# Cross-attention prologue: first keys chunk by chunk in four banks, one buffer per x tile, values reordered

**Trace summary.** The page is one execution under the profiler, slowest core; times in us unless marked ns, Lnnn a source line. Parts: engine busy times, 40 slices in busy tenths (PEclk is TensorE's granted clock), DMA queues, the critical chain, the costliest instruction groups (busy, mean ns, idle before and its releaser), DMA issues.

```text
span 844.8 us, 18445 instructions
## 1 busy us (share of the span) xinstructions
PE 811.8 (96%) x7414; PEld 643.9 (76%) x7414; DVE 419.1 (50%) x920; ACT 319.4 (38%) x676; POOL 363.3 (43%) x268
## 2 busy tenths in 40 slices
PE   5989899999999999999999999999997999999998
PEld 4867677777777777777787778877875778888886
DVE  5533444444444444445847366566586743635151
ACT  4213333333333333344335335264352343426140
POOL 2521744444444444436547334543364573344420
PEclk9999999999999999999999999999997999999999
DMA  8203111111111111122211010300101231243201
GB/s 282 75 4 92 48 48 47 47 47 47 47 47 47 47 47 47 47 81 87 93 49 51 16 35 2 100 26 26 50 2 50 74 117 59 100 149 101 100 1 50
DMA packets 21918, 52.42 MB, mean 62 GB/s; under 512 B 3057, under 2 KB 9329, under 8 KB 21745
## 3 DMA queue, kind: packets, MB, share of 16 engines
q1 hardware_dynamic: 21872, 51.79, 18.8%
HBM read 49.61 MB, written 2.16 MB: 61 GB/s over the span
## 4 chain that ended last, share of the span: by engine, by line
PE 86%; DVE 7%; DMA 2%; POOL 2%; issue 1%; ACT 1%; SPq 1%; POOLq 0%; DVEq 0%; ACTq 0%
PE proj L133 21%; PE proj L135 20%; PE proj L134 20%; PE quad L133 4%; PE quad L135 4%; PE quad L134 4%; PE quad L1489 2%; PE quad L1440 2%; PE quad L1553 2%; PE tr L1472 2%; PE quad L1472 2%; PE quad L1563 1%; DMA mask_raw<-in_mask 1%; PE tr L1517 1%; DMA res<-in_ctx_main 1%
## 5 line engine op out<-in xcount | busy, mean ns | idle before, releaser
L499 POOL TENSOR_TENSOR unit_lo<-raw,unit_hi 128x1024 fp32r<-128x1024 f32 x50 | 123.5, 2479 | 117.9 <-ACT unit_hi L720 117.3
L133 PE MATMUL proj<-unit_hi 128*128 128x512 f32 x384 | 158.1, 412 | 4.7 <-DVE unit_lo L1245 2.4
L135 PE MATMUL proj<-unit_hi,unit_lo 128*128 128x512 f32 x384 | 151.4, 394 | 0.0
L134 PE MATMUL proj<-unit_lo,unit_hi 128*128 128x512 f32 x384 | 151.0, 393 | 0.0
L133 PE MATMUL proj<-xt_s_hi,unit_hi 128*128 128x512 f32 x256 | 101.5, 396 | 2.9 <-DVE pr_t L1213 2.9
L134 PE MATMUL proj<-xt_s_lo,unit_hi 128*128 128x512 f32 x256 | 99.8, 390 | 0.0
L135 PE MATMUL proj<-xt_s_hi,unit_lo 128*128 128x512 f32 x256 | 99.6, 389 | 0.0
L133 PEld LDWEIGHTS proj<-unit_hi 128*128 128x128 f32 x384 | 72.8, 190 | 31.6 <-issue 14.8
L135 PEld LDWEIGHTS proj<-unit_hi,unit_lo 128*128 128x128 f32 x384 | 72.8, 190 | 16.2
L134 PEld LDWEIGHTS proj<-unit_lo,unit_hi 128*128 128x128 f32 x384 | 73.1, 190 | 13.4
L682 ACT ACTIVATE probs<-probs,exp_bias 128x257 f32<-128x257 f32 x128 | 63.5, 500 | 30.8 <-DVE exp_bias L988 30.8
(11 more groups left out here) (186 smaller groups left out, 1516.4 us busy)
## 6 DMA issues: line engine op xcount, KB each, us to landing
raw<-in_units SPq DMA_DIRECT2D x50, 512.0 KB, 3.7
res<-in_ctx_main SPq DMA_DIRECT2D x16, 768.0 KB, 4.4
x_raw<-in_x SPq DMA_DIRECT2D x8, 256.0 KB, 5.0
v_last_now<-vlast_scratch SPq DMA_DIRECT2D x64, 32.0 KB, 1.8
res<-in_x SPq DMA_DIRECT2D x2, 1024.0 KB, 6.1
out<-res SPq DMA_DIRECT2D x8, 256.0 KB, 3.4
mask_raw<-in_mask SPq DMA_DIRECT2D x16, 64.2 KB, 4.0
raw<-in_wq SPq DMA_DIRECT2D x1, 1024.0 KB, 9.7
```

The lines of the kernel that those rows point to most:

```text
L133: pe.matmul(out, left[0], right[0], start=first, stop=False)
L134: pe.matmul(out, left[0], right[1], start=False, stop=False)
L135: return pe.matmul(out, left[1], right[0], start=False, stop=last)
L499: pool.tensor_tensor(lo[:, at, :], unit_raw[v], hi[:, at, :].bitcast(F32), ALU.subtract).then_inc(unit_ready, 1)
```

**Starting point.**

| what | us or share |
| --- | --- |
| median of three runs | 844.7 |
| profiled execution, its own time | 846.56 |
| its span | 844.8 |
| TensorE busy | 811.8 (96%) |
| VectorE / GpSimd / ScalarE busy | 419.1 / 363.3 / 319.4 |
| mean granted TensorE clock | 0.988 |
| TensorE's share of the chain that ended last | 86% |

**Computes.**

```python
xn = layernorm(x)                            # (32, 32, 512)
q = (xn @ Wq).reshape(32, 32, 16, 32)        # 16 heads of 32
k = (ctx @ Wk).reshape(32, 257, 16, 32)      # ctx: (32, 257, 384)
v = (ctx @ Wv).reshape(32, 257, 16, 32)
s = einsum("bihd,bjhd->bhij", q, k) * 32 ** -0.5
x = x + einsum("bhij,bjhd->bihd", softmax(masked(s)), v).reshape(32, 32, 512) @ Wo
```

**Change tried.** The loads of the key weights and of the first pair's context alternate in chunks of 128 context features. Each chunk is split and multiplied at once for all four key blocks, which accumulate side by side in four banks (`first_key_bank`); `last_rows` comes after them. Each of the eight x tiles has its own buffer and is normed in place; the loads of tiles 4 to 7 wait for nothing. The last two transposes of x go to banks of `score_bank`. Value blocks 0 and 1 come before the first transposes, block 2 after them, block 3 after the queries of the first half; the 257th value row comes before the queries.

```diff
@@ -165,6 +165,8 @@
         score_bank = [quad[:, 0, :], quad[:, 1, :], *tr]
         out_bank = [quad[:, 2, :], quad[:, 3, :]]
         query_bank = [score_bank[0:2], out_bank]
+        first_key_bank = [*proj, *out_bank]
+        xt_bank = [*tr, *tr, *tr, *score_bank[0:2]]
         probs_bank = [tr, score_bank[0:2]]
 
         ident = sb("ident", [P, P])
@@ -216,8 +218,8 @@
             k_even = sb("k_even", [P, KC, 2, ROW], F32, cross)
             v_even = sb("v_even", [P, 2, 2, D], F32, cross)
             with ExitStack() as first:
-                x_raw = [sb(f"x_raw{i}", [P, D], F32, first) for i in range(HT)]
-                x_hat = [sb(f"x_hat{i}", [P, D], F32, first) for i in range(2)]
+                x_raw = [sb(f"x_raw{i}", [P, D], F32, first) for i in range(TILES)]
+            x_hat = x_raw
             k_all = [k_even, sb("k_odd", [P, KC, 2, ROW], F32, cross)]
             v_sb = [v_even, sb("v_odd", [P, 2, 2, D], F32, cross)]
             q_now = [sb(f"q_now{i}", [P, KC, 2, SEQ], F32, cross) for i in range(2)]
...
@@ -386,21 +389,20 @@
             sp.dma_start(last_raw[:], ctx_last).then_inc(last_in, 16)
             for c in range(CC):
                 sp.dma_start(wk_raw[:, c, :], wk[:, c, :]).then_inc(wk_in[c], 16)
-            load_pair(0, 0)
+                sp.dma_start(ctx_raw[0][:, c, :], ctx_main[0, :, c, :]).then_inc((ctx_in[0], *first_in)[c], 16)
             for t in range(2):
                 load_x(t)
             sp.dma_start(wv_raw, wv).then_inc(w_in[0], 16)
             for t in range(2, HT):
                 load_x(t)
             sp.dma_start(wq_raw, wq).then_inc(w_in[1], 16)
+            for t in range(HT, TILES):
+                load_x(t)
             load_mask(0, 0)
             load_mask(0, 1)
-            sp.wait_ge(w_lo, 4)
+            sp.wait_ge(w_lo, 6)
             load_pair(0, 1)
-            for t in range(HT, TILES):
-                sp.wait_ge(x_hat_ready, t - HT + 1)
-                load_x(t)
-            sp.wait_ge(w_lo, 6)
+            sp.wait_ge(w_lo, 8)
             for v in range(2):
                 load_unit(0, v)
 
...
@@ -696,7 +698,7 @@
                     for bank in range(2):
                         act.wait_ge(q_full[bank], 2)
                 at = slice((t % HT) * P, (t % HT) * P + P)
-                act.activation(x_t[0][:, :, at], tr[t % 2][:].rearrange("p (c n) -> p c n", c=KC), ACT.Copy
+                act.activation(x_t[0][:, :, at], xt_bank[t][:].rearrange("p (c n) -> p c n", c=KC), ACT.Copy
                                ).then_inc(xt_hi, 1)
 
             def copy_q(h, j):
@@ -802,25 +804,27 @@
             for c in range(CC):
                 act.wait_ge(wk_in[c], 16)
                 act.activation(wk_s[0][:, c, :], wk_raw[:, c, :], ACT.Copy).then_inc(w_hi, 1)
-            act.wait_ge(ctx_in[0], 16)
-            act.activation(ctx_s[0][0][:], ctx_raw[0][:], ACT.Copy).then_inc(first_hi, 1)
+                act.wait_ge((ctx_in[0], *first_in)[c], 16)
+                act.activation(ctx_s[0][0][:, c, :], ctx_raw[0][:, c, :], ACT.Copy).then_inc(w_hi, 1)
             high_w(0, wv_raw, wv_s[0])
-            copy_k(0, 0, 1)
+            copy_k(0, 0, 1, first_key_bank[1])
+            copy_k(0, 0, 3, first_key_bank[3])
             high_w(1, wq_raw, wq_s[0])
-            copy_k(0, 0, 3)
-            for t in range(HT):
-                high_xt(t)
+            copy_v(0, 0, 0)
+            high_xt(0)
+            high_xt(1)
             act.wait_ge(last_k_done, 1)
             last_key(0, 0)
-            copy_v(0, 0, 0)
+            high_xt(2)
+            high_xt(3)
+            act.wait_ge(last_v_full, 1)
+            act.activation(v_last.rearrange("p a (g d) -> p a g d", g=4), out_bank[0][0:NB, :].rearrange("p (g a d) -> p a g d", g=4, a=4), ACT.Copy
+                           ).then_inc(last_v_done, 1)
             copy_q(0, 1)
             copy_q(0, 3)
             for t in range(HT, TILES):
                 high_xt(t)
             copy_v(0, 0, 1)
-            act.wait_ge(last_v_full, 1)
-            act.activation(v_last.rearrange("p a (g d) -> p a g d", g=4), out_bank[0][0:NB, :].rearrange("p (g a d) -> p a g d", g=4, a=4), ACT.Copy
-                           ).then_inc(last_v_done, 1)
             copy_q(1, 1)
             copy_q(1, 3)
             act.wait_ge(vlast_out, 16)
...
@@ -994,23 +998,21 @@
                 dve.tensor_copy(probs_t[:, b, 1].rearrange("p g n -> p (g n)"), probs_bank[b][1][:]).then_inc(pt_done[1], 1)
 
             def norm_stats(t):
-                dve.wait_ge(x_in[t % HT], 16 * (t // HT) + 16)
-                chain.step(dve.bn_stats(stats[:], x_raw[t % HT][:]))
+                dve.wait_ge(x_in[t], 16)
+                chain.step(dve.bn_stats(stats[:], x_raw[t][:]))
                 chain.wait()
                 dve.bn_aggr(mean_var[:, t, :], stats[:]).then_inc(var_ready, 1)
                 dve.wait_ge(var_ready, t + 1)
 
             def norm_apply(t):
                 dve.wait_ge(rstd_ready, t + 1)
-                if t >= 2:
-                    dve.wait_ge(xt_full[t % 2], t // 2)
-                dve.tensor_scalar(x_hat[t % 2][:], x_raw[t % HT][:], mean_var[:, t, 0:1], rstd[:, t:t + 1],
+                dve.tensor_scalar(x_hat[t][:], x_raw[t][:], mean_var[:, t, 0:1], rstd[:, t:t + 1],
                                   ALU.subtract, ALU.mult).then_inc(x_hat_ready, 1)
 
             def low_xt(t):
                 dve.wait_ge(xt_hi, t + 1)
                 at = slice((t % HT) * P, (t % HT) * P + P)
-                dve.tensor_tensor(x_t[1][:, :, at], tr[t % 2][:].rearrange("p (c n) -> p c n", c=KC),
+                dve.tensor_tensor(x_t[1][:, :, at], xt_bank[t][:].rearrange("p (c n) -> p c n", c=KC),
                                   x_t[0][:, :, at].bitcast(F32), ALU.subtract).then_inc(xt_lo[t % 2], 1)
 
             def copy_q(h, j):
@@ -1238,48 +1240,45 @@
             dve.sem_inc(heads_low, 2)
             low_w(1, last_raw[:], last_s, NB)
             for c in range(CC):
-                dve.wait_ge(w_hi, c + 2)
+                dve.wait_ge(w_hi, 2 * c + 2)
                 dve.tensor_tensor(wk_s[1][:, c, :], wk_raw[:, c, :], wk_s[0][:, c, :].bitcast(F32), ALU.subtract
                                   ).then_inc(w_lo, 1)
-            dve.wait_ge(first_hi, 1)
-            dve.tensor_tensor(ctx_s[0][1][:], ctx_raw[0][:], ctx_s[0][0][:].bitcast(F32), ALU.subtract
-                              ).then_inc(ctx_ready, 1)
-            dve.wait_ge(last_rows_full, 1)
-            dve.tensor_copy(last_rows, score_bank[0][:]).then_inc(last_rows_copied, 1)
+                dve.wait_ge(w_hi, 2 * c + 3)
+                dve.tensor_tensor(ctx_s[0][1][:, c, :], ctx_raw[0][:, c, :], ctx_s[0][0][:, c, :].bitcast(F32),
+                                  ALU.subtract).then_inc(w_lo if c < CC - 1 else ctx_ready, 1)
             norm_stats(0)
-            low_w(5, wv_raw, wv_s)
             norm_stats(1)
-            copy_k(0, 0, 0)
+            low_w(8, wv_raw, wv_s)
+            copy_k(0, 0, 0, first_key_bank[0])
             norm_apply(0)
+            copy_k(0, 0, 2, first_key_bank[2])
             norm_apply(1)
             norm_stats(2)
             norm_stats(3)
-            copy_k(0, 0, 2)
-            low_w(6, wq_raw, wq_s)
+            dve.wait_ge(last_rows_full, 1)
+            dve.tensor_copy(last_rows, score_bank[0][:]).then_inc(last_rows_copied, 1)
+            copy_v(0, 0, 0)
+            norm_apply(2)
+            norm_apply(3)
+            low_w(9, wq_raw, wq_s)
+            low_xt(0)
+            low_xt(1)
             dve.wait_ge(last_k_full, 1)
             dve.tensor_copy(k_last[:], score_bank[1][:].rearrange("p (g n) -> p g n", g=4)[:, :, 0:NB]
                             ).then_inc(last_k_done, 1)
-            low_xt(0)
-            low_xt(1)
-            norm_apply(2)
-            norm_apply(3)
+            copy_v(0, 0, 1)
             low_xt(2)
             low_xt(3)
-            copy_v(0, 0, 0)
-            for t in range(HT, HT + 2):
+            for t in range(HT, TILES):
                 norm_stats(t)
-                norm_apply(t)
-            norm_stats(6)
+            norm_apply(4)
+            norm_apply(5)
             copy_q(0, 0)
-            norm_stats(7)
-            copy_q(0, 2)
-            low_xt(4)
-            low_xt(5)
             norm_apply(6)
             norm_apply(7)
-            low_xt(6)
-            low_xt(7)
-            copy_v(0, 0, 1)
+            copy_q(0, 2)
+            for t in range(HT, TILES):
+                low_xt(t)
             copy_q(1, 0)
             copy_q(1, 2)
             dve.wait_ge(vlast_out, 16)
@@ -1445,10 +1444,12 @@
 
             def transpose_x(t):
                 pe.wait_ge(x_hat_ready, t + 1)
-                if t >= 2:
+                if t >= TILES - 2:
+                    pe.wait_ge(q_done[t % 2], 2)
+                elif t >= 2:
                     pe.wait_ge(xt_lo[t % 2], t // 2)
                 for c in range(KC):
```

(59 more changed lines are left out.)

**Forecast.** TensorE was taken to bound the kernel almost everywhere, leaving only its prologue waits and low-clock stretches to win. Savings of 9.9 us, less a new wait and low clock, gave net 7.7 us: 837 us, range 833 to 841.

**After the run.** New time over old: 0.9897, so faster.

The changed kernel took 834.5 us (median of four runs, 833.29 to 838.29) against 845.06 us for the kernel before in the same comparison: ratio 0.9897, 95% interval 0.9863 to 0.9931. Timed again later, beside other executions of the kernel before, it took 834.95 us against 842.15 us: ratio 0.9900, interval 0.9867 to 0.9932. About one per cent is won.

What follows compares the result with a forecast made beforehand.

Steps and rivals of the forecast that it cites:

- The early start of the keys: Prologue: key matmuls start with the first chunk, about 6.5 us; keys and last rows end near 18.4, saving 4.3 us.
- the 3.0 us that TensorE waited for the normed x tiles 6 and 7: Prologue: with a buffer each, normed tiles no longer wait for a transpose, which returns 3.0 us.
- the 1.4 us of low clock behind that wait: Prologue, after the wait for the normed tiles: seven matmuls at the low clock, 1.4 us returned.
- the 1.2 us for the copy of the 257th value row: Prologue: TensorE's wait for this copy goes, as the value row comes earlier; 1.2 us returned.
- The new wait ahead of the second half's queries: Prologue, after the last two transposes: queries wait for the tiles' split behind ScalarE's copies, 1.7 us lost.
- the 0.5 us set aside for low clock behind it: Prologue, after the new wait before the second half's queries: low clock, 0.5 us lost, weighed by a half chance.
- the loop would not change: Behind the prologue: no change, since what the loop waits for is issued at the prologue's end.
- strongest way to no gain: Prologue: VectorE's tighter order stalls TensorE 3 us before values and again before queries, with low clock; 845 us.

**Why the prediction came near, and where it missed.**

The main cause: the prologue is 8.4 us shorter because TensorE's waits and low-clock stretches in it were taken out, 3.4 us up to the end of the first pair's keys (19.49 instead of 22.89 us) and 5.0 us between there and the first scores (38.0 instead of 43.0 us). The forecast was 837 us with a net gain of 7.7 us; the kernel took 834.5 us, a gain of 10.6 us in the first comparison and 7.2 us in the second.

The early start of the keys, forecast to save 4.3 us, was right in kind and too large by 0.9 us. The first product was put at 6.5 us and came at 6.27; but the low clock was sized at eight matmuls and lasted for twelve intervals of 0.43 us, so keys and last rows ended at 19.49 us instead of 18.4. The forecast also counted from 22.7 us, where the last key product of the kernel before starts; it ends at 22.89. With the loading and splitting by chunks alone undone the scores start 4.9 us later, and with the chunks alone made in the kernel before only 1.7 us earlier: the start counts in full only with the new order behind it, because in the old one TensorE waits 1.2 us for VectorE's copy of the 257th rows and 0.5 us for x tiles 2 and 3.

The step that failed is the reason given for the 3.0 us that TensorE waited for the normed x tiles 6 and 7: that normed tiles "with a buffer each no longer wait for a transpose". That the number came out is luck: the change also moved these two norms forward on VectorE. In the kernel before the buffers were not what held them: the transposes of tiles 4 and 5, which free the two, had ended by 36 us. VectorE had the norms of tiles 6 and 7 behind the low parts (of the float32 split) of tiles 4 and 5, which wait for the queries of the first half; and when the norms came, at 44.09 us, GpSimd was splitting the next context. The timeline of VectorE in the kernel before:

```profile
44.09 2.62 DVE L1007 TENSOR_SCALAR x_hat<-x_raw,mean_var,rstd 128x512 f32<-128x512 f32 x1
```

and of GpSimd:

```profile
42.92 3.44 POOL L473 TENSOR_TENSOR unit_lo<-res,unit_hi 128x1536 fp32r<-128x1536 f32 x1
```

One norm took 2.62 us instead of 0.55, so about 2.1 of the 3.0 us were this hold. In the changed kernel the same two norms run as that split begins; VectorE, then GpSimd:

```profile
34.57 1.31 DVE L1009 TENSOR_SCALAR x_raw<-x_raw,mean_var,rstd 128x512 f32<-128x512 f32 x2
35.68 4.18 POOL L473 TENSOR_SCALAR unit_hi<-res 128x1536 fp32r<-128x1536 f32 x1
```

Moving just these two norms ahead of the low parts in the kernel before, with the old buffers, took the wait from 3.0 us to nothing; taking the buffers away from the whole change moved the scores by 0.5 to 0.6 us.

The rest of the sum: the 1.4 us of low clock behind that wait and the 1.2 us for the copy of the 257th value row came back as forecast. The new wait ahead of the second half's queries was put at 1.7 us and measured 1.8 us, but the 0.5 us set aside for low clock behind it was not needed. About 0.65 us were not in the sum: the gaps at the transposes of tiles 2 to 5, 1.21 and 1.49 us from product to product, became 1.03 and 1.02. These terms make 4.5 us (3.0 + 1.4 + 1.2 + 0.65 - 1.8) of the 5.0 measured; the remaining half is spread too thin to name. So 4.3 us were forecast for the start and 3.4 for the rest; it was 3.4 and 5.0. The two misses have opposite signs, and that their sum comes as near as 8.4 to 7.7 us is in part luck.

That the loop would not change held: 778.9 us from the first scores to the end before and 779.0 after, with 6.8 and 6.9 us of clock withheld there (length times one less the granted clock). The forecast's strongest way to no gain, that VectorE's tighter order would stall TensorE for 3 us ahead of the values and of the queries, did not come true: one wait of 1.8 us is all that the trace has between the first key and the scores.

What stays open is the price of each part in time. Moving the two norms alone took 4.5 us out of the prologue behind the keys in its trace, yet the kernel took 841.28 us against 842.35 us for the kernel before beside it. The part behind the prologue spans 773 to 779 us in the traces, with the same code: there the granted clock took nothing in one trace and up to 6.9 us in others. So a gain of this size on one part is not told apart by the medians.

**What to carry to other kernels.**

When one engine waits for another, look first at what stands ahead of the awaited instruction in the other's program, and at what else it may be held by; more buffers help only where they let it move. A short VectorE instruction from SBUF to SBUF should stand ahead of a long GpSimd one, not beside it. A gain in a prologue is read at a fixed point of the trace, here the first score matmul, which came back within 0.4 us in two traces of either kernel, while the times of the kernel before scatter over 10 us (837.81 to 847.80). What lies behind that point is compared only together with the granted clock there.

**What the runs showed of the hardware.**

VectorE's norm of a 128x512 tile, 0.54 us alone, took 2.62 us beside GpSimd's subtraction in the kernel before, and 3.91 and 3.78 us beside the two halves of GpSimd's split in the changed kernel with the old buffers put back; each time it ended 0.3 to 0.4 us behind the GpSimd instruction. VectorE's subtraction that reads a PSUM bank was not held: in the kernel before two took 1.29 us from 42.88 us on, beside that same GpSimd subtraction, and 1.30 us at 48.09, when the split was over. The Trainium skill, "SBUF — State Buffer", section "Who interferes with whom", says that the two engines share a port pair, that beside a VectorE instruction in one of its two-port modes whoever issues first holds the pair for the whole instruction, and that `tensor_scalar` is among the operations that can run in such a mode. These traces agree on the hold; in which mode the norm ran, no run shows.

The hold is seen the other way round too. GpSimd's addition on a 128x1 tile ahead of the inverse root, 0.22 to 0.24 us alone, took 1.83 us in the kernel before, where it was issued 0.03 us behind the start of a VectorE subtraction of 1.76 us from SBUF, and ended 0.1 us behind it.

In the first stretch of work the granted clock is recorded as 1.00, but there matmuls follow each other at 0.43 us for twelve intervals in the changed kernel; only the spacing of the matmuls shows the lower level. The Trainium skill, "TensorE: Matmul & The Clock Gate", section "What's actually happening", says that the throttled clock is the default and that activity releases it, which agrees with that stretch. Behind the wait of 3.0 us in the kernel before seven matmuls ran at 0.43 us, and in its second trace five did; the granted clock in 44:54 us is 0.83 in both. Behind the wait of 1.8 us in the changed kernel none did, and the granted clock there is 1.00.
